# Rounding the rotary angles step by step before the sine and cosine tables are built

## The diff under test

The scale of the first Exp changes its sign, so that INV holds the powers and not their inverses. A new helper `q64` rounds 64 columns to a given number of binary digits: the exponent from a Ln, a power of two from an Exp, and casts to integers and back. It is called once on the powers, which are then inverted by Ln and Exp, and once on the inverses. The angles in RB are then rounded in four blocks of 512 columns in the same manner, with ties going to the even neighbour. All of it comes before the reduction of the angles by multiples of two pi, and uses buffers that exist already. `vop` is an operation on VectorE, with its wait for the one before it.

```diff
--- before.py
+++ after.py
@@ -209,10 +209,124 @@
         wait("gpsimd", gS, g_setup)
 
         wait("scalar", gS, g_setup)
-        a_inv = op("scalar", lambda e: e.activation(INV[:], J64[:], AF.Exp, scale=-LN1E4_64), aS)
+        a_inv = op("scalar", lambda e: e.activation(INV[:], J64[:], AF.Exp, scale=LN1E4_64), aS)
         wait("vector", gS, g_setup)
         wait("vector", aS, a_inv)
-        op("vector", lambda e: e.tensor_scalar(RB[:], WS2[:], INV[:], None, AL.mult))
+        LN2 = math.log(2.0)
+        A1 = RRB[:, 0, 0:64]
+        A2 = RRB[:, 1, 0:64]
+        B1 = RRB[:, 0, 64:128]
+        B2 = RRB[:, 1, 64:128]
+        K64 = KI[:, 0:64]
+        mq = [None]
+
+        def vop(fn, sem=None):
+            return op("vector", fn, sem)
+
+        def q64(srcT, dstT, t1, t2, s1):
+            wait("scalar", vS, mq[0])
+            m = op("scalar", lambda e: e.activation(t1, srcT, AF.Ln), aS)
+            wait("vector", aS, m)
+            vop(lambda e: e.tensor_scalar(t2, t1, 1.0 / LN2, None, AL.mult))
+            vop(lambda e: e.tensor_copy(K64, t2))
+            vop(lambda e: e.tensor_copy(t1, K64))
+            vop(lambda e: e.tensor_tensor(dstT, t2, t1, AL.is_lt))
+            vop(lambda e: e.tensor_tensor(t1, t1, dstT, AL.subtract))
+            m = vop(lambda e: e.tensor_scalar(t2, t1, -LN2, s1 * LN2, AL.mult, AL.add), vS)
+            wait("scalar", vS, m)
+            m = op("scalar", lambda e: e.activation(dstT, t2, AF.Exp), aS)
+            wait("vector", aS, m)
+            vop(lambda e: e.tensor_scalar(t2, dstT, 0.5, None, AL.add))
+            vop(lambda e: e.tensor_copy(K64, t2))
+            vop(lambda e: e.tensor_copy(dstT, K64))
+            vop(lambda e: e.scalar_tensor_tensor(t2, dstT, 2.0 ** (23 - s1), srcT,
+                                                 AL.mult, AL.mult))
+            vop(lambda e: e.tensor_scalar(dstT, t2, 0.5, None, AL.add))
+            vop(lambda e: e.tensor_copy(K64, dstT))
+            vop(lambda e: e.tensor_copy(t2, K64))
+            m = vop(lambda e: e.tensor_scalar(dstT, t1, LN2, 14.0 * LN2, AL.mult, AL.add), vS)
+            wait("scalar", vS, m)
+            m = op("scalar", lambda e: e.activation(t1, dstT, AF.Exp), aS)
+            wait("vector", aS, m)
+            vop(lambda e: e.tensor_scalar(dstT, t1, 0.5, None, AL.add))
+            vop(lambda e: e.tensor_copy(K64, dstT))
+            vop(lambda e: e.tensor_copy(t1, K64))
+            mq[0] = vop(lambda e: e.scalar_tensor_tensor(dstT, t1, 2.0 ** -37, t2,
+                                                         AL.mult, AL.mult), vS)
+
+        vop(lambda e: e.memset(A1, 1.0))
+        mq[0] = vop(lambda e: e.tensor_scalar(A2, A1, INV[:], None, AL.mult), vS)
+        q64(A2, A1, B1, B2, 23)
+        wait("scalar", vS, mq[0])
+        op("scalar", lambda e: e.activation(B1, A1, AF.Ln), aS)
+        m = op("scalar", lambda e: e.activation(A2, B1, AF.Exp, scale=-1.0), aS)
+        wait("vector", aS, m)
+        mq[0] = None
+        q64(A2, A1, B1, B2, 11)
+        vop(lambda e: e.tensor_scalar(RB[:], WS2[:], RRB[:, 0, 0:1], None, AL.mult))
+        mq[0] = vop(lambda e: e.memset(RB[:, 0:1], 1.0), vS)
+        for stq in range(4):
+            c0 = 512 * stq
+            qsl = slice(c0, c0 + 512)
+            W_ = WS[:, qsl]
+            W2_ = WS2[:, qsl]
+            R0 = RRB[:, 0, :]
+            R1 = RRB[:, 1, :]
+            TAs = TA[:, qsl]
+            def rt_to(mkd, mks):
+                for hh in range(2):
+                    vop(lambda e, hh=hh, mks=mks: e.tensor_copy(KI[:], mks(hh)))
+                    vop(lambda e, hh=hh, mkd=mkd: e.tensor_copy(mkd(hh), KI[:]))
+
+            def mk_ws(h, c0=c0):
+                return WS[:, c0 + 256 * h:c0 + 256 * h + 256]
+
+            def mk_ws2(h, c0=c0):
+                return WS2[:, c0 + 256 * h:c0 + 256 * h + 256]
+
+            def mk_r0(h):
+                return RRB[:, 0, 256 * h:256 * h + 256]
+
+            def mk_r1(h):
+                return RRB[:, 1, 256 * h:256 * h + 256]
+
+            wait("scalar", vS, mq[0])
+            m = op("scalar", lambda e, qsl=qsl, W_=W_: e.activation(W_, RB[:, qsl], AF.Ln), aS)
+            wait("vector", aS, m)
+            vop(lambda e, W_=W_, W2_=W2_: e.tensor_scalar(W2_, W_, 1.0 / LN2, None, AL.mult))
+            rt_to(mk_ws, mk_ws2)
+            vop(lambda e, TAs=TAs, W_=W_, W2_=W2_: e.tensor_tensor(TAs, W2_, W_, AL.is_lt))
+            vop(lambda e, W_=W_, TAs=TAs: e.tensor_tensor(W_, W_, TAs, AL.subtract))
+            m = vop(lambda e, W_=W_, W2_=W2_:
+                    e.tensor_scalar(W2_, W_, -LN2, 11.0 * LN2, AL.mult, AL.add), vS)
+            wait("scalar", vS, m)
+            m = op("scalar", lambda e, W2_=W2_, R0=R0: e.activation(R0, W2_, AF.Exp), aS)
+            wait("vector", aS, m)
+            vop(lambda e, W2_=W2_, R0=R0: e.tensor_scalar(W2_, R0, 0.5, None, AL.add))
+            rt_to(mk_r0, mk_ws2)
+            vop(lambda e, R1=R1, R0=R0, qsl=qsl:
+                e.scalar_tensor_tensor(R1, R0, 2.0 ** 12, RB[:, qsl], AL.mult, AL.mult))
+            vop(lambda e, W2_=W2_, R1=R1: e.tensor_scalar(W2_, R1, 0.5, None, AL.add))
+            rt_to(mk_r0, mk_ws2)
+            vop(lambda e, W2_=W2_, R0=R0, R1=R1: e.tensor_sub(W2_, R0, R1))
+            vop(lambda e, TAs=TAs, W2_=W2_: e.tensor_scalar(TAs, W2_, 0.5, None, AL.is_equal))
+            vop(lambda e, W2_=W2_, R0=R0: e.tensor_scalar(W2_, R0, 0.5, None, AL.mult))
+            rt_to(mk_r1, mk_ws2)
+            vop(lambda e, W2_=W2_, R1=R1: e.tensor_scalar(W2_, R1, -2.0, None, AL.mult))
+            vop(lambda e, R1=R1, R0=R0, W2_=W2_: e.tensor_add(R1, R0, W2_))
+            vop(lambda e, R1=R1, TAs=TAs: e.tensor_tensor(R1, R1, TAs, AL.mult))
+            vop(lambda e, R0=R0, R1=R1: e.tensor_tensor(R0, R0, R1, AL.subtract))
+            m = vop(lambda e, W2_=W2_, W_=W_:
+                    e.tensor_scalar(W2_, W_, LN2, 14.0 * LN2, AL.mult, AL.add), vS)
+            wait("scalar", vS, m)
+            m = op("scalar", lambda e, W2_=W2_, R1=R1: e.activation(R1, W2_, AF.Exp), aS)
+            wait("vector", aS, m)
+            vop(lambda e, W2_=W2_, R1=R1: e.tensor_scalar(W2_, R1, 0.5, None, AL.add))
+            rt_to(mk_r1, mk_ws2)
+            mq[0] = vop(lambda e, qsl=qsl, R1=R1, R0=R0:
+                        e.scalar_tensor_tensor(RB[:, qsl], R1, 2.0 ** -37, R0,
+                                               AL.mult, AL.mult), vS)
+        vop(lambda e: e.memset(RB[:, 0:1], 0.0))
         for cc in range(8):
             sl = slice(256 * cc, 256 * cc + 256)
             op("vector", lambda e, sl=sl: e.tensor_scalar(WS2[:, sl], RB[:, sl], 1.0 / TWO_PI, None, AL.mult))
```

## The program it belongs to

```python
inv_freq = 1.0 / ROPE_BASE ** (jnp.arange(0, head_dim, 2) / head_dim)
t = jnp.arange(seq_len) * scaling_factor
freqs = jnp.einsum('i,j->ij', t, inv_freq)
c, s = jnp.sin(freqs), jnp.cos(freqs)
...
xn = _layernorm(x)
Q, K, V = proj(Wq), proj(Wk), proj(Wv)          # on xn, 16 heads of 128
Q, K = _apply_rope(Q, c, s), _apply_rope(K, c, s)
attn = softmax(where(causal, Q @ K.T * scale, -inf))
x = x + (attn @ V) @ Wo.T + (xn @ w_ternary.T + bias)
```

## Baseline

| | before |
|---|---|
| time, median of 2 runs | 2378.52 us (2377.64 to 2379.4) |
| the profiled execution, its own time | 2381.23 us |
| its span on the slowest core | 2379.8 us (cores: 2361.9 to 2379.8) |
| TensorE matmul busy | 1955.2 us, 82% |
| VectorE busy | 680.7 us, 29% |
| ScalarE busy | 901.8 us, 38% |
| mean granted TensorE clock, slowest core | 0.859 |
| 0 to 40 us: TensorE / VectorE / ScalarE busy | 0 / 24.6 / 4.7 us |

### Its profile

One profiled execution on the slowest core, in us unless ns is written; L12 is line 12 of the kernel. 1 busy time (PEld: TensorE's weight loads), 2 busy tenths in 40 slices (PEclk: granted clock), 3 DMA queues, 4 the chain that ended last, 5 costly groups with the idle time before them and its releaser, 6 DMA issues.

```text
span 2379.8 us, 27798 instructions; the slowest of 8 cores (2361.9 to 2379.8 us)
## 1 busy us (share of the span) xinstructions
PE 1955.2 (82%) x7256; PEld 703.4 (30%) x7256; DVE 680.7 (29%) x1229; ACT 901.8 (38%) x1601; POOL 81.6 (3%) x162
## 2 busy tenths in 40 slices
PE   1337887888888797878888897888888779999998
PEld 0002232313233231323223231323223234444443
DVE  4574222122222222222222222222222222232222
ACT  2231536353444536253444536354453522111110
POOL 2000000000000000000000000000000000000000
PEclk9677787979888897978789797978878789999999
DMA  8543020202020120202020120202011034444332
GB/s 140 137 138 117 18 54 10 62 1 62 1 63 18 45 54 10 62 1 63 1 62 21 42 54 10 62 1 63 18 27 41 14 93 146 139 139 130 124 107 80
DMA packets 42277, 144.40 MB, mean 61 GB/s; under 512 B 5264, under 2 KB 5264, under 8 KB 35984
## 3 DMA queue, kind: packets, MB, share of 16 engines
q0 software_dynamic: 16640, 58.73, 13.0%
q1 hardware_dynamic: 23184, 67.13, 8.3%
q10 hardware_dynamic: 2304, 16.78, 2.2%
HBM read 151.00 MB, written 16.78 MB: 71 GB/s over the span
## 4 chain that ended last, share of the span: by engine, by line
PE 59%; ACT 18%; DVE 9%; issue 6%; DMA 5%; POOL 1%; ACTq 1%; DVEq 1%; another core or an unknown queue 0%; POOLq 0%
PE PSC L378 10%; PE PSC L724 9%; PE PSC L732 9%; PE PSC L502 9%; PE PSC L549 6%; PE PS L440 4%; PE PL L433 4%; PE PSC L424 4%; DMA QSW<-QR 3%; ACT PT L561 3%; ACT PT L571 3%; ACT PTX L568 2%; ACT PT L584 2%; DMA AH<-xt 2%; DVE RRB L305 2%
## 5 line engine op out<-in xcount | busy, mean ns | idle before, releaser
L549 PE MATMUL PSC<-QF,KF 128*128 128x512 bf16 x640 | 296.5, 493 | 79.5 <-ACT PT L584 65.2
L584 ACT ACTIVATE PT<-PSC,NEGC 128x512 bf16<-128x512 f32 x384 | 263.8, 687 | 119.5 <-PE PSC L549 72.7
L378 PE MATMUL PSC<-XN,WQB 128*128 128x512 bf16 x1024 | 259.8, 417 | 35.0 <-DVE AH L446 27.1
L502 PE MATMUL PSC<-XN,WVB 128*128 128x512 bf16 x1024 | 234.6, 381 | 17.6 <-ACT QR L392 17.6
L600 DVE TENSOR_TENSOR PTP<-PT 128x512 bf16<-128x512 bf16 x320 | 136.1, 425 | 392.3 <-ACT PT L584 203.0
L378 PE MATMUL PSC<-XN,WKB 128*128 128x512 bf16 x1024 | 224.4, 380 | 0.0
L424 PE MATMUL PSC<-PT,VH 128*128 128x512 bf16 x384 | 184.4, 491 | 39.4 <-DVE PT L580 38.9
L392 ACT ACTIVATE QR<-PSC 128x512 bf16<-128x512 f32 x128 | 76.4, 597 | 283.0 <-PE PSC L378 273.6
L433 PE MATMUL PL<-PTP,onescol 128*1 128x512 bf16 x320 | 149.3, 466 | 32.5 <-DVE PTP L600 26.3
L424 PE MATMUL PPV<-PT,VH 128*128 128x512 bf16 x256 | 123.4, 482 | 55.2 <-DVE PT L580 53.7
L378 PEld LDWEIGHTS PSC<-XN,WQB 128*128 128x128 bf16 x1024 | 105.6, 105 | 193.8 <-issue 99.4
(11 more groups left out here) (120 smaller groups left out, 1533.0 us busy)
## 6 DMA issues: line engine op xcount, KB each, us to landing
WS<-wf SPq DMA_DIRECT2D x32, 1024.0 KB, 6.8
WS<-xt SPq DMA_DIRECT2D x64, 256.0 KB, 3.3
QSW<-QR POOLq DMA_DIRECT2D x64, 256.0 KB, 3.9
RB<-xt ACTq DMA_DIRECT2D x16, 1024.0 KB, 5.9
yt<-RRB SPq DMA_DIRECT2D x64, 256.0 KB, 3.2
AH<-xt POOLq DMA_DIRECT2D x16, 512.0 KB, 26.6
WQB<-wq POOLq DMA_DIRECT2D x16, 512.0 KB, 6.7
WKB<-wk POOLq DMA_DIRECT2D x16, 512.0 KB, 7.0
```

The source lines that it names most:

```text
L378: e.matmul(P[sbk][:], wbuf[:, 128 * ic:128 * ic + 128], XN[:, ic, sl], start=st_, stop=sp_),
L502: e.matmul(P[sbk][:], WVB[:, 128 * ic:128 * ic + 128], XN[:, ic, sl], start=st_, stop=sp_),
L549: e.matmul(P[bank][:], KF[:, 128 * tc:128 * tc + 128], QF[:, qsl], start=True, stop=True), tS)
L584: e.activation(PT[:, slot, :], P[bank][:], AF.Exp, bias=NEGC[:], scale=SCALE), aS)
```

## Expected

ScalarE's order was taken as the bound: layer norm squares stand behind the sines, all later work behind them. A 110 us chain less 7 us of load waits gives 103 us; 2378.5 + 103 = 2481.5, predicted 2482 us, range 2466 to 2499.

## Measured

Change in run time: +3.8%.

The changed kernel takes 2468.35 us, the median of 11 runs, against 2379.13 us for the kernel before (10 runs). The ratio is 1.0385, with a 95% interval of 1.0358 to 1.0411. In four of the runs before and one of the changed kernel the cores of a die had a lower granted clock and the time was 3% to 9% longer; all ratios, and the times of the kernels in the experiments, leave such runs out. The profiled execution of the changed kernel took 2487.85 us; one of its cores (core 5, the one shown) needed 2486.5 us and the other seven 2447.6 to 2462.9 us, so its span isn't representative. For sums I use the mean over the eight cores: 2369.5 us before, 2457.7 us after.

A forecast was written before the change was run, and what follows sets the result against it.

The forecast's parts named there:

- a delay of 110 us ahead of the layer norm: Before the layer norm's squares: four blocks at 92 us plus 18 us for 64-column roundings, inversion, memsets and one table load.
- 7 us of load waits: At the layer norm's squares: with loads landed, sixteen take about 15 us instead of 22, giving back 7 us.
- the chain adds its full length: Ahead of the sines: the change removes nothing and adds a serial VectorE and ScalarE chain, starting the squares 110 us later.
- Ln and Exp alternate without a table load: On ScalarE in the roundings: Ln and Exp alternate without a reload, as one load serves four pairs of them.
- The one table load that the prediction added to the 64-column part: Ahead of the sines: one table load, counted with the 64-column roundings, inversion and memsets in 18 us.
- a block costs 23 us: Per 512 columns of angles: casts 8.8 us, scalings 5.0, two-tensor operations 6.3, ScalarE visits with handovers 3.0.
- the 64-column part: Ahead of the four blocks: 64-column rounding of 7.7 us run twice, with inversion, memsets and one table load, 18 us.
- the 80 casts: In the four blocks, 20 each: a 256-column cast takes 0.34 us plus 0.10 us wait, 8.8 us per block.
- nothing changes behind the layer norm, the clock included: Behind the layer norm: no term in the sum; nothing in the trace ties TensorE's clock to a pause at the start.
- the pause lets it rise to 0.90, for 2393 us: TensorE after its pause: clock 0.90 instead of 0.859 shrinks 1955 busy us by 89 us; chance of within 2%: 0.02.

## Afterwards

### Why the prediction was right

The prediction was 103 us more, by a delay of 110 us ahead of the layer norm less 7 us of load waits; the time rose by 92 us, from 2379.13 to 2468.35 us. The main cause of the measured outcome is the length of a serial chain on VectorE and ScalarE ahead of the two sines, behind which the first squares of the layer norm stand in ScalarE's order, and behind them all work of TensorE. It moves the start of the squares from 45.75 to 147.43 us. A kernel in which plain multiplications of the same length replaced the whole rounding took 2469 to 2478 us against 2464 to 2488 us for the changed kernel; the ratios to the kernel before are 1.041 and 1.0385, with overlapping intervals.

Point by point:

- That the chain adds its full length, as nothing else runs beside it. Right. With the rounding of the four blocks of 512 columns done twice, the end of the layer norm came another 86.6 us later and the time rose by another 88 us, for four blocks of 21.6 to 22.0 us each.
- That about 7 us come back because the squares no longer wait for their loads. Right, with 8.1 us: the first sixteen squares took 14.1 us instead of 22.2 us. In a kernel without the four blocks, which keeps only the two roundings of 64 columns and the inversion, the squares started 14.7 us later and the kernel lost 9 us.
- That Ln and Exp alternate without a table load. Right: between the load at 6.58 us, for the first Exp, and the one for the sines at 136.95 us, ScalarE's timeline has none. By the Trainium skill, "ScalarE: Activation LUTs", section "Table sets: the hidden batching unit", one set holds both exp and ln; the trace agrees. The one table load that the prediction added to the 64-column part, 1.3 us, never came.
- That a block costs 23 us and the 64-column part (both roundings of 64 columns and the inversion) 18 us, together a delay of 110 us. This is the step that was mis-sized, by 8 us: the delay of the squares measured 101.7 us. Four blocks took 86.6 us and not 92, 5.4 us less, as the kernel that does them twice shows; some 3.7 us of it are the 80 casts, which were priced at 0.34 us, as the mean of their group before (335 ns), and measured 294 ns. The 64-column part delayed the multiplication that makes the angles from 8.18 to 23.92 us, 15.7 us and not 18; 1.3 us of the difference is the table load that never came. About 1 us more came from the 24 operations of 256 columns that both kernels have, which also fell to 294 ns.
- That nothing changes behind the layer norm, the clock included. Right but for a few us: the last broadcast matmul of the layer norm came 94.4 us later and the time rose by 92 us (85 to 98 us by the interval, 0.0385 of 2379 us); in the mean of the cores the span grew by 88.2 us, so some 6 us came back behind the layer norm. The granted clock outside the idle start was 0.859 before and 0.863 after. That the pause lets it rise to 0.90, for 2393 us, is refuted: with the blocks done twice, after a pause of 235 us, it was 0.861. Why 6 us came back stays open: with the plain multiplications it was under 2 us, with the blocks done twice 6 us again.

So the sum was 103 us for a measured 92 us. The mechanism held. Of the 11 us of difference 8 are the delay, most of it the price of short operations, 1 is the larger gain at the loads, and the rest lies behind the layer norm.

### What to carry to other kernels

Before pricing work that is cheap by an engine's busy share, ask what stands behind it in the program order of each engine: VectorE was busy 29% of the span, and still nearly each microsecond added ahead of the sines came out at the end, except for the 8 us that a load wait had left free. Take the price of a short operation from its single instructions and not from the mean of its group, where the group overlaps other work. A plain delay of the same length, put in place of the suspected code, tells in one run whether the length of a chain or its content costs the time.

### What the runs showed that I had not expected

GpSimd issued its DMAs more slowly beside long operations of VectorE, and short operations of VectorE took longer in the stretch in which GpSimd issued. The kernel before, timeline of VectorE while GpSimd issued its loads (7.12 to 18.28 us) and after:

```profile
9.57 0.29 DVE L218 TENSOR_SCALAR WS<-RB 128x256 f32<-128x256 f32 x1
...
11.92 0.43 DVE L220 CAST WS<-KI 128x256 f32<-128x256 int32 x1
12.46 0.42 DVE L218 TENSOR_SCALAR WS<-RB 128x256 f32<-128x256 f32 x1
...
19.36 0.29 DVE L219 CAST KI<-WS 128x256 int32<-128x256 f32 x1
```

The same form takes 0.29 us once GpSimd is done, and 0.29 to 0.43 us before; the 338 ns that the group of L218 shows are a mean of both. GpSimd's timeline, first of the kernel before, then of the changed kernel, then of the one with 77 plain multiplications of 2048 columns:

```profile
7.12 9.50 POOL L77 DMA_DIRECT2D AH<-xt  x16 [0.62 <-POOL ident L203]
```

```profile
7.12 8.64 POOL L77 DMA_DIRECT2D AH<-xt  x16 [0.62 <-POOL ident L203]
```

```profile
7.12 19.80 POOL L77 DMA_DIRECT2D AH<-xt  x16 [0.62 <-POOL ident L203]
```

Issuing the same 16 loads took 9.50 us beside operations of 256 columns, 8.64 us beside operations of 64 columns and 19.80 us beside those of 2048. In the last case one issue took 1.24 us in the mean, nearly the 1.33 us from one long multiplication to the next. By the Trainium skill, "SBUF — State Buffer", section "Who interferes with whom", VectorE's two-port modes, which casts and scalings can enter, and GpSimd share a pair of ports that one holds for a whole instruction; the slower issues fit this. No run here left GpSimd's issuing out or moved it, so the cause of the 0.43 us, and the shared ports as the reason of either, is argued and not shown. The slower issues cost nothing: with the plain multiplications no square of the layer norm waited for a load.
